# A gated FFN on one Trainium2 core: the down projection moves in front of the up products

## The chip, the core and the metric

The kernel runs on one core of a Trainium2 chip. The metric is the device time of one execution in microseconds (us), from the first to the last instruction and what lies around them. Three executions of the kernel before were timed. One further execution was taken with the hardware profiler, and all rows come from it.

The engines are named as in the profile: PE is TensorE (matrix products, with PEld its weight loads), DVE is VectorE, ACT is ScalarE, POOL is GpSimd, SP is SyncE, which starts DMAs. L1142 is line 1142 of the kernel.

## What is computed

Two layers over x of 8 sequences, 256 tokens and 128 channels. Layer 0 makes its input by masked attention pooling, then a quantised FFN with two layer norms, and is added to x. Layer 1 is a mixture of eight experts and one shared expert, then a dense gated FFN on the mixture, added again. Cut to what matters here:

```python
# layer 0
x = x + L0_ffn(L0_cond(x, ...))            # tanh, softmax, layer norm, GELU, layer norm
# layer 1, mixture
g = einsum('bsd,edf->ebsf', h, Wg)         # "gate", F = 512
u = einsum('bsd,edf->ebsf', h, Wu)         # "up"
outs = einsum('ebsf,efd->ebsd', silu(g) * u, Wd)   # "down"
mixed = (1 - sg) * einsum('be,ebsd->bsd', probs, outs) + sg * shared_expert(h)
# layer 1, FFN on the mixture, hidden size 384
x = x + (silu(mixed @ wg.T) * (mixed @ wu.T)) @ wd.T
```

## The kernel before

The 2048 tokens are cut into four tiles (0 to 3) of 512 tokens. Everything is held with the features on the 128 partitions and the tokens along the free dimension. A weight matrix of layer 1 is cut into pieces of 128 hidden features, and one piece is a **chunk**: gate and up make 128 hidden features of 512 tokens, and down multiplies them back. A tile has 9 experts of 4 chunks, 36 in all. The FFN on the mixture has 3 chunks; those of tile t run inside tile t+1, at places 5, 7 and 8 there, and those of tile 2 at places 36 to 38 of tile 3. Chunks are numbered through, 0 to 155: tile 0 has 0 to 35, tile 1 has 36 to 74, tile 2 has 75 to 113, tile 3 has 114 to 152, and 153 to 155 are the FFN of tile 3. The **place** is the number within the tile: chunk 46 is place 10 of tile 1.

Every fp32 product is made of three: values are split into a high and a low part (`_hi`, `_lo`), and hi*hi, lo*hi and hi*lo are added up in PSUM (`three`, L1140 to L1144).

A chunk g passes through the engines as follows:

- PE: `gate_up(g)` makes gate into `gate_ps[g % 2]` and up into `up_ps[g % 2]`. Gate first waits until SILU g-2 has emptied its bank (`silu_ok`), up until product g-2 has (`prod_ok`).
- ACT: `gate_silu(g)`, L630, reads `gate_ps` and writes `silu`.
- DVE: `multiply(g)`, L937, is silu times `up_ps`; it needs both. This is the **product**.
- ACT: `high(g)`, L624, copies the product to `h_hi`. In ACT's queue it stands at the next place, in front of SILU g+1.
- DVE (L925) or POOL (L531), by a fixed list of places: `low(g)`, product minus `h_hi`, into `h_lo`.
- PE: `down(g)` multiplies `h_hi` and `h_lo` with the down weights into one of two banks of `down_ps`. An expert's four downs share a bank, and the first of the next user waits until DVE has read it (`read_ok`). An expert's down is three matmuls of 512 columns; that of an FFN chunk is twelve of 128.
- DVE: `mix` (L951, L953) reads the bank of a finished expert into the sum, `output` (L966) that of the FFN.

Each engine has its own queue, written out by hand, and takes its instructions in that order. When a down is done is set by the list `DUE` (L118 to L127): at place p all downs up to place p-6 (p-3 in tile 3) must have been issued. Two places are exceptions: from place 10 on everything up to 7 is due, from place 23 on everything up to 21. So four downs are due at place 10, five at place 23, none at places 2 to 5, 11 to 13 and 24 to 27 (tiles 0 to 2), and one at most other places.

Tiles 0 to 2 also carry layer 0 of the next tile. It is cut into slots, `layer0(slot, t)` on every engine, one slot per place (in tile 0 two at the last three places). Behind a chunk's matmuls PE issues the slot's own: L1100 pooling (slot 9), L1106 and L1114 the first product of the FFN (slots 17 to 20; its results z are read by DVE, L867), L1125 transposes (slots 28 to 34; ACT copies them out, L614), L1137 transposes of the finished row x1 (slot 38), which wait for DVE's L915. At slot 22 ACT computes four GELUs (L601). After the last slot of a tile the next tile's `xT_hi` and `xT_lo` are made, and gate of its first chunk waits for them.

The core of PE's loop before:

```python
gate_up(g)
downs(since + 1, DUE[g])
if ahead is not None:
    for slot in slots_at(t, pos):
        layer0(slot, ahead)
```

Of the kernel before, what the change touches and what calls it, by code (L numbers as in the profile page):

```python
# [61 lines left out]
def at_least(eng, sem, value):  # L62

    if isinstance(value, int) and value <= 0:
        return
    eng.wait_ge(sem, value)


def build(nc, x, itok, fside, sgate, c_w1, c_b1, c_v, ln1_g, ln1_b, w1, b1, ln2_g, ln2_b, w2, b2,
          Wg, Wu, Wd, Sg, Su, Sd, w_gate, w_up, w_down, out):  # L70
    B, S, D = x.shape
    A = c_w1.shape[1]
    H = w1.shape[0]
    E, _, F = Wg.shape
    H1 = w_gate.shape[0]
    NX = E + 1
# [22 lines left out]
    def group(g):  # L99
        t = TILE_OF[g]  # L100
        kind, c = SEQ[t][g - BASE[t]]
        return (t, c // FC) if kind == "expert" else (t - 1, "ffn")
# [9 lines left out]
    def bank_free(k):  # L112

        earlier = [q for q in FIRST_OF if BANK[q] == BANK[k] and FIRST_OF[q] < FIRST_OF[k]]
        return TAKEN[max(earlier, key=FIRST_OF.get)] if earlier else 0


    DUE = []  # L118
# [22 lines left out]
    with ExitStack() as ctx:  # L141
# [208 lines left out]
        def low_done(g):  # L350

            mine = sum(by_dve(n) == by_dve(g) for n in range(g + 1))
            return (lo_dve_ok if by_dve(g) else lo_pool_ok), mine

        def slots_at(t, pos):
            return FIRST_SLOTS[pos] if t == 0 else (pos,)
# [17 lines left out]
        def expert_split(eng, e, parts=3):  # L374

            eng.wait_ge(whi_ok, 3 * e + parts)
            eng.wait_ge(wlo_ok, 3 * e + parts)
# [644 lines left out]
        def _(pe):  # L1022
# [117 lines left out]
            def three(dst, w_hi, w_lo, m_hi, m_lo, first, last, shared=False):  # L1140

                pe.matmul(dst, w_hi, m_hi, start=first, stop=False, skip_group_check=shared)  # L1142
                pe.matmul(dst, w_hi, m_lo, start=False, stop=False, skip_group_check=shared)  # L1143
                return pe.matmul(dst, w_lo, m_hi, start=False, stop=last, skip_group_check=shared)  # L1144

            def gate_up(g):
                t = TILE_OF[g]
                kind, c = SEQ[t][g - BASE[t]]
                if kind == "expert":
                    if c == 0:  # L1150
                        pe.wait_ge(xhi_ok, t + 1)
                    if c % FC == 0 and t == 0:
                        expert_split(pe, c // FC, 2)
                    w = [(wx_hi[:, c // FC, a:a + P], wx_lo[:, c // FC, a:a + P])
                         for a in ((c % FC) * P, F + (c % FC) * P)]
                    m = xT_hi[:, :], xT_lo[:, :]
                else:
                    if c == 0:
                        pe.wait_ge(wflo_ok, 1)
                        pe.wait_ge(yhi_ok, group(g)[0] + 1)  # L1160
                        pe.wait_ge(ylo_ok, group(g)[0] + 1)
                    w = [(wf_hi[:, n, c * P:(c + 1) * P], wf_lo[:, n, c * P:(c + 1) * P]) for n in range(2)]
                    m = y_hi[:, :], y_lo[:, :]
                at_least(pe, silu_ok, g - 1)
                if kind == "expert" and c == 0:
                    pe.matmul(gate_ps[:, g % 2, :], w[0][0], m[0], start=True, stop=False)
                    pe.matmul(gate_ps[:, g % 2, :], w[0][1], m[0], start=False, stop=False)
                    pe.wait_ge(xlo_ok, t + 1)
                    pe.matmul(gate_ps[:, g % 2, :], w[0][0], m[1], start=False, stop=True).then_inc(gate_ok, 1)
                else:  # L1170
                    three(gate_ps[:, g % 2, :], *w[0], *m, True, True).then_inc(gate_ok, 1)
                at_least(pe, prod_ok, g - 1)
                three(up_ps[:, g % 2, :], *w[1], *m, True, True).then_inc(up_ok, 1)

            def down(g):
                t = TILE_OF[g]
                kind, c = SEQ[t][g - BASE[t]]
                k = group(g)
                n = g % RING
                pe.wait_ge(hi_ok, g + 1)  # L1180
                pe.wait_ge(*low_done(g))
                if g == FIRST_OF[k]:
                    at_least(pe, read_ok, bank_free(k))
                if kind == "expert":
                    e, f = c // FC, c % FC
                    if f == 0 and t == 0:
                        expert_split(pe, e)
                    a = 2 * F + f * P
                    ins = three(down_ps[:, BANK[k], :], wx_hi[:, e, a:a + P], wx_lo[:, e, a:a + P], h_hi[:, n, :],
                                h_lo[:, n, :], f == 0, f == FC - 1)  # L1190
                else:
                    for j in range(NBLK):
                        ins = three(down_ps[:, BANK[k], j * D:(j + 1) * D], h_hi[:, n, j * P:(j + 1) * P],
                                    h_lo[:, n, j * P:(j + 1) * P], wf_hi[:, 2, c * P:(c + 1) * P],
                                    wf_lo[:, 2, c * P:(c + 1) * P], c == 0 and j == 0, c == GC - 1, shared=True)
                ins.then_inc(down_ok, 1)

            def downs(first, last):
                for g in range(first, last + 1):
                    down(g)  # L1200

            def tile(t, ahead):
                for pos in range(len(SEQ[t])):
                    g = BASE[t] + pos
                    since = DUE[g - 1] if g else -1
                    if t > 0 and pos == 0:
                        downs(since + 1, g - 3)
                        since = g - 3
                    gate_up(g)
                    downs(since + 1, DUE[g])  # L1210
                    if ahead is not None:
                        for slot in slots_at(t, pos):
                            layer0(slot, ahead)
# [21 lines left out]
            for t in range(NT):  # L1235
                tile(t, t + 1 if t + 1 < NT else None)
            downs(DUE[-1] + 1, BASE[NT] - 1)
            for g in range(BASE[NT], CHUNKS):
                gate_up(g)
            downs(BASE[NT], CHUNKS - 1)  # L1240


# [21 lines left out]
```

## Time and profile before

| | us |
|---|---|
| three timed executions | 460.86, 458.19, 460.60 |
| their median | 460.6 |
| the profiled execution | 463.38 |
| its span, first to last instruction | 461.4 |

The profiled execution took 2.0 us beside its span. Its mean granted clock of PE is 0.955 of full speed. A share of busy time is a mean over the whole span; waits are put down to whoever ended them. A matmul's duration in the timeline includes its way through the array, so that the next one starts before it ends: the pace of PE is read from starts.

### The profile page before, as it was taken

To read this page: it belongs to the slowest core of one execution; us is meant where nothing else is said; L and a number is where in the kernel's file an instruction comes from. 1 tells how busy PE (TensorE), PEld (TensorE's weight loads), DVE (VectorE), ACT (ScalarE), POOL (GpSimd) and SP (SyncE) were. 2 spreads that over 40 slices of the span, in tenths; PEclk is the share of its full clock that TensorE was granted. 3 is DMA by queue.
4 is the path that set the end of the run, shared out by engine and by line. 5 is a ranking of instruction groups with operands and counts; after the bars stand their busy time and mean duration, and the time that the engine had idled before them with its cause. 6 is when DMAs were issued, how large, how long until landed. Compare 5 with 4: busy or idle time off the path is not lost.

```text
span 461.4 us, 6106 instructions
## 1 busy us (share of the span) xinstructions
PE 420.7 (91%) x1926; PEld 316.5 (69%) x1926; DVE 309.0 (67%) x637; ACT 284.6 (62%) x490; POOL 181.9 (39%) x198
## 2 busy tenths in 40 slices
PE   5972799999988999999899999999899999999995
PEld 2641566766656767777577767777577888888885
DVE  2889458678997556577886655677886654554553
ACT  5386565768678446477687537477687555555541
POOL 8211333336443532434653532533653145345320
PEclk9987589999989989999999989999999999999996
DMA  8441031011000000000000000000000000000000
GB/s 243 126 137 48 23 91 58 35 50 42 1 1 0 25 0 0 2 23 2 0 0 2 24 0 1 1 23 2 1 1 1 0 1 1 1 0 1 1 23 25
DMA packets 14768, 11.73 MB, mean 25 GB/s; under 512 B 1424, under 2 KB 11920, under 8 KB 14736
## 3 DMA queue, kind: packets, MB, share of 16 engines
q1 hardware_dynamic: 14496, 11.32, 8.2%
q8 instruction: 16, 0.26, 0.2%
q14 instruction: 16, 0.13, 0.1%
q10 hardware_dynamic: 240, 0.02, 0.0%
HBM read 10.28 MB, written 1.05 MB: 25 GB/s over the span
## 4 chain that ended last, share of the span: by engine, by line
PE 53%; ACT 12%; DVE 9%; issue 6%; POOL 2%; ACTq 0%; DVEq 0%
PE down_ps L1142 6%; PE down_ps L1144 6%; PE down_ps L1143 6%; PE gate_ps L1142 6%; PE up_ps L1142 5%; PE up_ps L1144 5%; PE up_ps L1143 5%; PE gate_ps L1143 5%; PE gate_ps L1144 5%; DVE silu L937 5%; ACT silu L630 4%; ACT h_hi L624 3%; ACT hid L605 1%; POOL h_lo L531 1%; DVE lnx L848 1%
## 5 line engine op out<-in xcount | busy, mean ns | idle before, releaser
L531 POOL TENSOR_TENSOR h_lo<-silu,h_hi 128x512 fp32r<-128x512 f32 x102 | 135.2, 1326 | 185.7 <-ACT h_hi L624 185.6
L937 DVE TENSOR_TENSOR silu<-silu,up_ps 128x512 f32<-128x512 f32 x156 | 106.7, 684 | 92.5 <-PE up_ps L1144 63.6
L624 ACT ACTIVATE h_hi<-silu 128x512 fp32r<-128x512 f32 x156 | 98.4, 630 | 113.5 <-DVE silu L937 113.4
L630 ACT ACTIVATE silu<-gate_ps 128x512 f32<-128x512 f32 x156 | 91.6, 587 | 28.4 <-PE gate_ps L1144 20.6
L1142 PE MATMUL up_ps<-xT_hi,wx_hi 128*128 128x512 f32 x144 | 59.9, 416 | 5.4 <-DVE silu L937 5.1
L1142 PE MATMUL gate_ps<-xT_hi,wx_hi 128*128 128x512 f32 x140 | 62.8, 449 | 1.9 <-ACT silu L630 1.9
L1144 PE MATMUL up_ps<-xT_hi,wx_lo 128*128 128x512 f32 x144 | 58.0, 403 | 0.0
L1143 PE MATMUL up_ps<-xT_lo,wx_hi 128*128 128x512 f32 x144 | 58.0, 403 | 0.0
L1142 PE MATMUL down_ps<-h_hi,wx_hi 128*128 128x512 f32 x144 | 57.5, 399 | 0.0
L1143 PE MATMUL down_ps<-h_lo,wx_hi 128*128 128x512 f32 x144 | 56.9, 395 | 0.0
L1144 PE MATMUL down_ps<-h_hi,wx_lo 128*128 128x512 f32 x144 | 56.9, 395 | 0.0
L1144 PE MATMUL gate_ps<-xT_hi,wx_lo 128*128 128x512 f32 x140 | 56.4, 403 | 0.0
L1143 PE MATMUL gate_ps<-xT_lo,wx_hi 128*128 128x512 f32 x140 | 56.3, 402 | 0.0
L925 DVE TENSOR_TENSOR h_lo<-silu,h_hi 128x512 fp32r<-128x512 f32 x54 | 37.2, 689 | 25.6 <-ACT h_hi L624 24.8
L1142 PEld LDWEIGHTS up_ps<-xT_hi,wx_hi 128*128 128x128 f32 x144 | 27.9, 194 | 18.1 <-DVE silu L937 12.3
L1142 PEld LDWEIGHTS gate_ps<-xT_hi,wx_hi 128*128 128x128 f32 x140 | 27.1, 193 | 14.2 <-ACT silu L630 6.6
L1144 PEld LDWEIGHTS up_ps<-xT_hi,wx_lo 128*128 128x128 f32 x144 | 27.9, 194 | 6.7
L1143 PEld LDWEIGHTS up_ps<-xT_lo,wx_hi 128*128 128x128 f32 x144 | 28.0, 194 | 5.8
L1144 PEld LDWEIGHTS down_ps<-h_hi,wx_lo 128*128 128x128 f32 x144 | 27.2, 189 | 6.5
L1143 PEld LDWEIGHTS down_ps<-h_lo,wx_hi 128*128 128x128 f32 x144 | 27.3, 189 | 6.2
L1142 PEld LDWEIGHTS down_ps<-h_hi,wx_hi 128*128 128x128 f32 x144 | 27.2, 189 | 6.2
L1144 PEld LDWEIGHTS gate_ps<-xT_hi,wx_lo 128*128 128x128 f32 x140 | 27.1, 193 | 6.4
(200 smaller groups left out, 628.5 us busy)
## 6 DMA issues: line engine op xcount, KB each, us to landing
stage<-in_L_cond_Wg SPq DMA_DIRECT2D x8, 256.0 KB, 2.9
stage<-in_L_cond_Wu SPq DMA_DIRECT2D x8, 256.0 KB, 2.6
stage<-in_L_cond_Wd SPq DMA_DIRECT2D x8, 256.0 KB, 2.9
xin<-in_x SPq DMA_DIRECT2D x4, 256.0 KB, 2.8
out<-x_all SPq DMA_DIRECT2D x4, 256.0 KB, 2.2
x_all<-in_L_ffn_w SPq DMA_DIRECT2D x2, 256.0 KB, 3.5
b_bc<-in_L_ffn_b SPq DMA_DIRECT2D x1, 256.0 KB, 4.8
g_bc<-in_L_ffn_ln_g SPq DMA_DIRECT2D x1, 256.0 KB, 4.5
```

The costliest lines, as they stand in the source:

```text
L531: pool.tensor_tensor(h_lo[:, g % RING, :], prod[:, g % 3, :], h_hi[:, g % RING, :].bitcast(F32), ALU.subtract).then_inc(lo_pool_ok, 1)
L605: act.activation(hid[:, j, :], hid[:, j, :], ACT.Identity, bias=magic[:, 0:1], scale=am2[:, 2, j:j + 1]).then_inc(q2f_ok, 1)
L624: act.activation(h_hi[:, g % RING, :], prod[:, g % 3, :], ACT.Copy).then_inc(hi_ok, 1)
L630: act.activation(silu[:, g % 3, :], gate_ps[:, g % 2, :], ACT.Silu).then_inc(silu_ok, 1)
L848: ins = dve.scalar_tensor_tensor(out=lnx[:, j, :], in0=lnx[:, j, :], scalar=a1[:, j:j + 1], in1=be1_bc[:, :], op0=ALU.mult, op1=ALU.add)
L925: dve.tensor_tensor(h_lo[:, g % RING, :], prod[:, g % 3, :], h_hi[:, g % RING, :].bitcast(F32), ALU.subtract).then_inc(lo_dve_ok, 1)
L937: dve.tensor_tensor(prod[:, g % 3, :], silu[:, g % 3, :], up_ps[:, g % 2, :], ALU.mult)\
L1142: pe.matmul(dst, w_hi, m_hi, start=first, stop=False, skip_group_check=shared)
L1143: pe.matmul(dst, w_hi, m_lo, start=False, stop=False, skip_group_check=shared)
L1144: return pe.matmul(dst, w_lo, m_hi, start=False, stop=last, skip_group_check=shared)
```

## The change

`gate_up` is given the numbers of the downs that are due and issues them itself, between gate and up. The caller no longer issues them behind it. The downs at the very start of a tile, those in front of chunk 153 and those at the end stay where they are, and so do all other engines' queues, buffers and semaphores.

```diff
-            def gate_up(g):
+            def gate_up(g, between):
...
                     three(gate_ps[:, g % 2, :], *w[0], *m, True, True).then_inc(gate_ok, 1)
+                for n in between:
+                    down(n)
                 at_least(pe, prod_ok, g - 1)
                 three(up_ps[:, g % 2, :], *w[1], *m, True, True).then_inc(up_ok, 1)
...
-                    gate_up(g)
-                    downs(since + 1, DUE[g])
+                    gate_up(g, range(since + 1, DUE[g] + 1))
...
             for g in range(BASE[NT], CHUNKS):
-                gate_up(g)
+                gate_up(g, ())
```

PE's queue at place 10 of tile 1 (chunk 46) before; `wf_hi` marks the down of an FFN chunk, `wx_hi` a product of an expert, and the waits are semaphores:

```order
L1142 MATMUL gate_ps<-xT_hi,wx_hi 128x512 [waits silu_ok]
L1143 MATMUL gate_ps<-xT_lo,wx_hi 128x512
L1144 MATMUL gate_ps<-xT_hi,wx_lo 128x512
L1142 MATMUL up_ps<-xT_hi,wx_hi 128x512 [waits prod_ok]
L1143 MATMUL up_ps<-xT_lo,wx_hi 128x512
L1144 MATMUL up_ps<-xT_hi,wx_lo 128x512
L1142 MATMUL down_ps<-h_hi,wx_hi 128x512 [waits read_ok,lo_pool_ok,hi_ok]
L1143 MATMUL down_ps<-h_lo,wx_hi 128x512
L1144 MATMUL down_ps<-h_hi,wx_lo 128x512
L1142 MATMUL down_ps<-wf_hi,h_hi 128x128 [waits read_ok,lo_pool_ok,hi_ok]
```

The same place now, its beginning:

```order
L1142 MATMUL gate_ps<-xT_hi,wx_hi 128x512 [waits silu_ok]
L1143 MATMUL gate_ps<-xT_lo,wx_hi 128x512
L1144 MATMUL gate_ps<-xT_hi,wx_lo 128x512
L1142 MATMUL down_ps<-h_hi,wx_hi 128x512 [waits read_ok,lo_pool_ok,hi_ok]
L1143 MATMUL down_ps<-h_lo,wx_hi 128x512
L1144 MATMUL down_ps<-h_hi,wx_lo 128x512
L1142 MATMUL down_ps<-wf_hi,h_hi 128x128 [waits read_ok,lo_pool_ok,hi_ok]
```

And the same place now, its end, behind the last of the four downs:

```order
L1144 MATMUL down_ps<-wf_hi,h_lo 128x128
L1142 MATMUL up_ps<-xT_hi,wx_hi 128x512 [waits prod_ok]
L1143 MATMUL up_ps<-xT_lo,wx_hi 128x512
L1144 MATMUL up_ps<-xT_hi,wx_lo 128x512
L1142 MATMUL gate_ps<-xT_hi,wx_hi 128x512 [waits silu_ok]
```

The three up matmuls of chunk 46 moved behind 30 matmuls of four downs, the second of which waits for `read_ok`.

PE's queue at the last place of tile 0 (chunk 35) before, from the last gate matmul on; L1137 is the transposes of x1:

```order
L1144 MATMUL gate_ps<-xT_hi,wx_lo 128x512
L1142 MATMUL up_ps<-xT_hi,wx_hi 128x512 [waits prod_ok]
L1143 MATMUL up_ps<-xT_lo,wx_hi 128x512
L1144 MATMUL up_ps<-xT_hi,wx_lo 128x512
L1142 MATMUL down_ps<-h_hi,wx_hi 128x512 [waits lo_pool_ok,hi_ok]
L1143 MATMUL down_ps<-h_lo,wx_hi 128x512
L1144 MATMUL down_ps<-h_hi,wx_lo 128x512
L1137 MATMUL bank_b<-ident,lnx 128x128 [waits x1_ok] x4
```

The same place now:

```order
L1144 MATMUL gate_ps<-xT_hi,wx_lo 128x512
L1142 MATMUL down_ps<-h_hi,wx_hi 128x512 [waits lo_pool_ok,hi_ok]
L1143 MATMUL down_ps<-h_lo,wx_hi 128x512
L1144 MATMUL down_ps<-h_hi,wx_lo 128x512
L1142 MATMUL up_ps<-xT_hi,wx_hi 128x512 [waits prod_ok]
L1143 MATMUL up_ps<-xT_lo,wx_hi 128x512
L1144 MATMUL up_ps<-xT_hi,wx_lo 128x512
L1137 MATMUL bank_b<-ident,lnx 128x128 [waits x1_ok] x4
```

Here one down changed its place with up: the down stood between up and the transposes, and now up stands directly in front of them.

## Rows read from the trace of the kernel before

**Rows 1.** The page's head: the span, and each engine's busy time and share.
```profile
span 461.4 us, 6106 instructions
...
PE 420.7 (91%) x1926; PEld 316.5 (69%) x1926; DVE 309.0 (67%) x637; ACT 284.6 (62%) x490; POOL 181.9 (39%) x198
```

**Rows 2.** Windows, tile 3: stretch, its length, busy us (instructions) of PE, PEld, DVE, ACT, POOL; granted clock; DMA.
```profile
380.00:440.00 60.00, 60.00 (x260) 48.65 (x259) 30.32 (x51) 34.78 (x58) 26.67 (x21) 1.00 0.00 1
```

**Rows 3.** PE's waits over the span: total us, times, longest us.
```profile
PE up_ps L1142 <- DVE silu L937: 5.1, 5, 2.4
```

**Rows 4.** Timeline of PE, tile 1, places 10 and 11: start us, us, instruction, [idle before <-releaser].
```profile
186.12 0.40 PE L1142 MATMUL down_ps<-h_hi,wx_hi 128*128 128x512 f32 x1
...
187.59 0.30 PE L1142 MATMUL down_ps<-wf_hi,h_hi 128*128 128x128 f32 x1 [0.61 <-DVE acc L951]
...
190.98 0.45 PE L1142 MATMUL gate_ps<-xT_hi,wx_hi 128*128 128x512 f32 x1
...
192.20 0.40 PE L1144 MATMUL up_ps<-xT_hi,wx_lo 128*128 128x512 f32 x1
```

**Rows 5.** Timeline of DVE, tile 1: products of chunks 46, 47, 56 and 57.
```profile
187.84 0.69 DVE L937 TENSOR_TENSOR silu<-silu,up_ps 128x512 f32<-128x512 f32 x1 [0.40 <-ACT silu L630]
...
192.70 0.69 DVE L937 TENSOR_TENSOR silu<-silu,up_ps 128x512 f32<-128x512 f32 x1 [3.04 <-PE up_ps L1144]
...
212.03 0.69 DVE L937 TENSOR_TENSOR silu<-silu,up_ps 128x512 f32<-128x512 f32 x1 [0.52 <-ACT silu L630]
...
214.08 0.68 DVE L937 TENSOR_TENSOR silu<-silu,up_ps 128x512 f32<-128x512 f32 x1
```

**Rows 6.** Timeline of ACT, tile 1: SILU 47, h_hi 47, SILU 48.
```profile
191.94 0.60 ACT L630 ACTIVATE silu<-gate_ps 128x512 f32<-128x512 f32 x1 [2.74 <-PE gate_ps L1144]
193.42 0.63 ACT L624 ACTIVATE h_hi<-silu 128x512 fp32r<-128x512 f32 x1 [0.89 <-DVE silu L937]
193.96 0.58 ACT L630 ACTIVATE silu<-gate_ps 128x512 f32<-128x512 f32 x1
```

**Rows 7.** Timeline of PE, tile 1: the last up matmuls of chunks 56 and 57.
```profile
211.15 0.39 PE L1144 MATMUL up_ps<-xT_hi,wx_lo 128*128 128x512 f32 x1
...
213.47 0.39 PE L1144 MATMUL up_ps<-xT_hi,wx_lo 128*128 128x512 f32 x1
```

**Rows 8.** Timeline of PE, tile 1, place 30: transposes of layer 0.
```profile
237.03 0.38 PE L1125 MATMUL bank_b<-ident_bf,q 128*128 128x128 bf16 x4 [0.44 <-ACT q2T L614]
```

**Rows 9.** Timeline of PE, tile 0: gate 11, last up of chunk 21, transposes at its end.
```profile
87.88 0.40 PE L1142 MATMUL gate_ps<-xT_hi,wx_hi 128*128 128x512 f32 x1
...
112.18 0.39 PE L1144 MATMUL up_ps<-xT_hi,wx_lo 128*128 128x512 f32 x1
...
152.55 1.10 PE L1137 MATMUL bank_b<-ident,lnx 128*128 128x128 f32 x4 [0.41 <-DVE lnx L915]
```

**Rows 10.** Timeline of DVE, tile 0: products of chunks 10 and 21.
```profile
86.95 0.68 DVE L937 TENSOR_TENSOR silu<-silu,up_ps 128x512 f32<-128x512 f32 x1
...
112.67 0.69 DVE L937 TENSOR_TENSOR silu<-silu,up_ps 128x512 f32<-128x512 f32 x1
```

**Rows 11.** Timeline of PE, the end of tile 1: transposes of x1.
```profile
255.60 0.60 PE L1137 MATMUL bank_b<-ident,lnx 128*128 128x128 f32 x4
```

**Rows 12.** Timeline of DVE, the end of tile 1: the last residual step.
```profile
253.72 1.12 DVE L915 SCALAR_TENSOR_TENSOR lnx<-bank_a,rs,xin 128x128 f32<-128x128 f32 x4
```

**Rows 13.** Timeline of PE, the end of tile 3: first matmul of its last down.
```profile
445.03 0.27 PE L1142 MATMUL down_ps<-wf_hi,h_hi 128*128 128x128 f32 x1
```

**Rows 14.** Timeline of POOL, the end of tile 3: h_lo of chunk 152.
```profile
443.40 1.28 POOL L531 TENSOR_TENSOR h_lo<-silu,h_hi 128x512 fp32r<-128x512 f32 x1 [2.89 <-ACT h_hi L624]
```

**Rows 15.** Windows of 2 us in tiles 0 and 1, columns as in rows 2.
```profile
126.00:128.00 2.00, 0.35 (x2) 0.00 (x0) 2.00 (x2) 0.00 (x0) 1.57 (x1) 1.00 0.00 0
...
130.00:132.00 2.00, 1.99 (x5) 1.61 (x6) 2.00 (x4) 1.97 (x4) 0.74 (x1) 0.50 0.00 0
...
186.00:188.00 2.00, 1.39 (x9) 0.89 (x8) 1.60 (x4) 1.12 (x2) 0.60 (x1) 1.00 0.00 0
```

## The prediction

> **What bounds the kernel now.** I read the page first: the span is 461.4 us and TensorE (PE) is busy for 91% of it [rows 1]. A mean over stages says little, so next came the windows. In tile 3, which has no layer 0 beside it, PE is busy 60.00 us of 60 [rows 2]: there a chunk costs its nine matmuls, and no order of these can be faster or slower. What the change can move lies in tiles 0 to 2. Third, the list of PE's waits: "up" waits for the product of two chunks earlier only 5 times, 5.1 us in all, the longest 2.4 us [rows 3]. Last, the timelines of tiles 0 and 1, engine by engine. There a second chain runs beside PE and for long stretches decides more than it: SILU on ScalarE (ACT), product on VectorE (DVE), h_hi on ACT, and only then the next SILU, because ACT takes them in that order. Rows 6 show the step: h_hi at 193.42, the next SILU at 193.96. From place 11 to about place 30 of a tile DVE and ACT also carry the next tile's layer norms, rounding and GELU in the same in-order queues, and this chain is the late one. What shows it: at place 30 PE stands still and waits for a copy by ACT, until 237.03 [rows 8]. So between places 11 and 30 a delay of the chain is a delay of the tile, and a gap of PE is not.
>
> **Part 1: the order inside a chunk.** Gate, down, up in place of gate, up, down: the same 1926 matmuls and weight loads, none added. Three 512-column matmuls take about 0.7 us (the starts 190.98 and 192.20 of rows 4 are five matmuls apart). "Up" ends 0.7 us later in its chunk for each down put in front of it. I cost this at nothing where the product starts well behind "up" and has the chain as its cover. Where the product follows straight on "up" and something hangs on it, it costs 0.7 us. Every other down waits for an h_lo three or six places old, so none of them is late by being 0.7 us earlier, except at the end (part 5).
>
> **Part 2: place 10, where four downs are due at once.** This is the main term. In tile 1 (chunk 46) PE ran gate, up, and then from 186.12 the four downs, with a stall in front of the second until 187.59, when DVE had freed the bank [rows 4]; gate 47 began at 190.98. "Up" was early, so product 46 ran at 187.84 [rows 5], under the downs. Now "up" stands behind the downs. They begin 0.7 us sooner, but the second still waits for the same DVE step, so they end at 190.98 as before, and "up" 46 runs from 190.98 to about 191.9 (the step from 190.98 to 192.20, less two starts of 0.23, plus 0.4 for the last one). Chunk 47 shows the lag from the last "up" matmul to the product: 192.20 + 0.40 = 192.60, product at 192.70 [rows 4, 5]. So product 46 comes at 192.0, over 4 us late, and ends at 192.7. Now the chain must be walked: h_hi 46 begins at 192.75, SILU 47 0.54 us behind it at 193.3 (it began at 191.94) [rows 6], it ends at 193.9, and product 47 starts at 193.9, where it started at 192.70 [rows 5]: **1.2 us late**. PE itself is only 0.7 us late, and at places 11 to 13 no down is due, so it catches up with the chain, not the reverse. DVE's layer norm work of place 10 now also sits behind product 46, but it is over when SILU 47 is. Tile 2 repeats tile 1. In tile 0 no stall is in it: the downs end at 87.88, "up" takes 0.7, product 10 starts at about 88.15 in place of 86.95 [rows 9, 10]: again 1.2. So 1.2 us in each of three tiles.
>
> **Part 3: places 20 and 21, where PE nearly catches the chain.** In tile 1 product 56 started at 212.03 and its last "up" matmul at 211.15; product 57 at 214.08 and its "up" at 213.47 [rows 5, 7]: slack of 0.5 and 0.2 us behind the end of "up". PE's z matmuls of places 18 and 19 read what ACT and DVE make, which is 1.2 late, and had about 0.1 us to spare, so I estimate PE itself at 1.1 late there; with the order's 0.7 "up" is 1.8 late. Product 57: 213.47 + 0.4 + 1.8 + 0.1 = 215.8, or 1.7 late: **0.5 us more**. In tile 0 product 21 followed straight on "up" (112.18 + 0.39 = 112.57, product at 112.67) [rows 9, 10], so 1.2 + 0.7 = 1.9: **0.7 us more**. GELU on ACT follows it, and from there the chain runs undisturbed to the copy that PE waits for at the end of the stretch.
>
> **Part 4: the end of a tile.** Product 35 of tile 0 feeds the last residual step on DVE, and PE waited for that already: its transposes at 152.55 come after 0.41 us of idle time [rows 9]. "Up" is 0.7 later, hence **0.7 us**. In tiles 1 and 2 the same DVE step ended at 253.72 + 1.12 = 254.84 and PE came at 255.60 [rows 11, 12]: 0.76 us of cover, which 0.7 just fits. I take 0; with the cover gone it is at most 0.7 in each.
>
> **Part 5: the end of tile 3.** The last down of tile 3 began at 445.03 and its h_lo on GpSimd (POOL) ended at 443.40 + 1.28 = 444.68 [rows 13, 14]: cover 0.35. Product 152 is 0.7 later and PE is not, so the down waits **0.4 us**. Chunks 153 to 155 have nothing in between and stay.
>
> **The gain.** Where "up" waited for a product with a down due behind it, the down now fills the wait: of the 5.1 us, 2.4 at a place without a down (27 of tile 0) stay, so at most 2.7 us of PE's waiting goes. All of it lies where the chain, not PE, is late, or ahead of a place where PE waits for ACT anyway, so I take 0.
>
> **Sum.** Tile 0: 1.2 + 0.7 + 0.7 = 2.6. Tiles 1 and 2: 1.2 + 0.5 = 1.7 each. End: 0.4. Together 6.4 us. The span goes from 461.4 to 467.8, and the profiled execution from 463.4 (2.0 around the span) to 469.8. The three timed runs have a median of 460.6, 2.8 under that; added there it gives **467.0 us**, 1.4% slower. The main term's ends: 0, if the chain finds slack I did not see, and about 4 us per tile, the whole delay of product 46, if nothing of it were caught up. I take 1.2, the walk along the rows: product 47 had 3.04 us of idle DVE time in front of it [rows 5], which swallows the rest.
>
> **A stall and the clock.** At place 10 PE's stall becomes 0.7 us longer. Rows: in tile 0 PE was busy only 0.35 of 2 us from 126, and from 130 to 132 its clock was granted at 0.50, which is 1.2 of 2.4 GHz; from 186 to 188, with this stall in it, it was busy 1.39 of 2 and the clock stayed at 1.00 [rows 15]. I take nothing for it. The Trainium skill (TensorE: Matmul & The Clock Gate, "HAM oscillation — how this bites in real kernels") describes kernels in which waits between bursts of matmuls lower the clock again and again; by that the longer stall would cost more than its length, which is the third rival. The trace agrees for the long stall at 126 us and not for the shorter one at 186.
>
> **Rivals.** (a) *The chain has slack*, and only parts 4 and 5 are left: 0.7 + 0.4 = 1.1, 461.7 us. For it: PE is the engine that is busy 91%. Against: PE waits for ACT at 237.03 in spite of it. (b) *PE sets the pace after all, and the hidden waits are the result*: this is the other side. The places are 14 and 15, where "up" waits with a down due; the price is the 2.7 us above, 457.9 us. It decides if product 47 is not late, so that PE's shorter path shows. For it: the waits are real [rows 3]. Against: four downs now stand before "up" at place 10. (c) *The clock falls at place 10* of tiles 1 and 2: a spell like that of 130 us, 2 us of which the row shows at half the clock, costs about its own length, some 2 us each, so 6.4 + 4 = 10.4, 471.0 us. For it: at 126 us it did. Against: the stall is 1.5 us, not 2.4. (d) *The change doesn't do what it says*: the order of PE's instructions shows that it does, and that 138 downs move past an "up".
>
> **How the numbers follow.** Main case 0.66, alone within 464.5 to 469.5; (a) or something between it and the main case 0.18; (b) 0.05; (c) 0.11. The range is 462.3 to 471.0: it leaves out (b) and the lower half of (a). One per cent, 4.6 us, is about what a measurement of this kernel can tell from no change. Slower by over 1% is (c) and nine tenths of the main case with a little of (a): 0.73. Within 1%: 0.24, from (a), (b) and the rest of the main case. Faster by over 1% would take more than all the waits that can be hidden: 0.03.
>
> **What would show it.** Right: in tile 1, counted from gate 46, PE's second down still released by DVE, product 46 about 4 us and product 47 about 1.2 us later against it; at place 21 the product straight behind "up"; in tile 0 a longer idle time before the transposes at the tile's end; tile 3 at the same pace; a stall in front of the last down of tile 3. Tiles 0, 1 and 2 longer by about 2.6, 1.7 and 1.7 us from first gate to first gate. Wrong: SILU 47 not later against gate 46, PE's waits for DVE before "up" gone and the tiles shorter, or a stretch at 0.50 in tiles 1 and 2 that was not there.

## The result, and the profile after

The changed kernel takes 470.87 us (467.93 to 472.29, 4 runs) against 460.73 us for the kernel before (4 runs, of which three are those shown ahead): a ratio of 1.023, 95% interval 1.0194 to 1.0266. The forecast was 467.0, range 462.3 to 471.0; 1.023 times the 460.6 us that it started from is 471.2, just above that range. In three later sets of runs the same kernel came to 1.0221 (1.0178 to 1.0264), 1.0158 (1.0107 to 1.0208) and 1.0201 (1.0158 to 1.0244). The direction holds in all four sets. The size varies, in part with TensorE's clock, as the experiments show.

The page's head, which answers to [rows 1]:

```profile
span 468.5 us, 6102 instructions
...
PE 423.1 (90%) x1922; PEld 317.3 (68%) x1926; DVE 309.2 (66%) x637; ACT 280.7 (60%) x490; POOL 181.2 (39%) x198
```

Two lines of PE's waits over the span, the first answering to [rows 3]:

```profile
PE up_ps L1142 <- DVE silu L937: 4.2, 4, 2.4
...
PE down_ps L1142 <- DVE acc L951: 2.6, 2, 1.3
```

A window of tile 3, as in [rows 2]:

```profile
390.00:450.00 60.00, 60.00 (x264) 48.78 (x263) 30.74 (x52) 31.84 (x58) 27.20 (x21) 1.00 0.00 1
```

The span grew by 7.1 us. Tile 3 has its old pace. What "up" waits for products fell by only 0.9 us, and the waits of downs for DVE's mix have a longest of 1.3 us.

Place 10 of tile 1 on PE, from the timeline: the stalled second down, the last matmul of up 46, gate 47. It answers to [rows 4].

```profile
188.81 0.30 PE L1142 MATMUL down_ps<-wf_hi,h_hi 128*128 128x128 f32 x1 [1.31 <-DVE acc L951]
...
192.73 0.39 PE L1144 MATMUL up_ps<-xT_hi,wx_lo 128*128 128x512 f32 x1
192.96 0.39 PE L1142 MATMUL gate_ps<-xT_hi,wx_hi 128*128 128x512 f32 x1
```

DVE's products 46, 47, 56 and 57, answering to [rows 5]:

```profile
193.22 0.69 DVE L937 TENSOR_TENSOR silu<-silu,up_ps 128x512 f32<-128x512 f32 x1 [4.56 <-PE up_ps L1144]
...
195.10 0.69 DVE L937 TENSOR_TENSOR silu<-silu,up_ps 128x512 f32<-128x512 f32 x1
...
214.78 0.69 DVE L937 TENSOR_TENSOR silu<-silu,up_ps 128x512 f32<-128x512 f32 x1 [0.86 <-PE up_ps L1144]
...
217.10 0.69 DVE L937 TENSOR_TENSOR silu<-silu,up_ps 128x512 f32<-128x512 f32 x1 [0.19 <-PE up_ps L1144]
```

ACT's h_hi 46 and SILU 47, answering to [rows 6]:

```profile
193.95 0.63 ACT L624 ACTIVATE h_hi<-silu 128x512 fp32r<-128x512 f32 x1 [4.92 <-DVE silu L937]
194.48 0.58 ACT L630 ACTIVATE silu<-gate_ps 128x512 f32<-128x512 f32 x1
```

Gate 46 stands 1.21 us later than before (185.85 against 184.64). Less that, product 46 is at 192.0, SILU 47 at 193.27 and product 47 at 193.89: the forecast's 192.0, 193.3 and 193.9. Products 56 and 57 now wait for "up".

PE at the ends of tiles 0, 1 and 3: the transposes (the first answers to [rows 9], the second to [rows 11]) and the last down of tile 3 [rows 13].

```profile
155.02 1.10 PE L1137 MATMUL bank_b<-ident,lnx 128*128 128x128 f32 x4 [1.11 <-DVE lnx L915]
...
258.63 0.60 PE L1137 MATMUL bank_b<-ident,lnx 128*128 128x128 f32 x4
...
452.18 0.30 PE L1142 MATMUL down_ps<-wf_hi,h_hi 128*128 128x128 f32 x1 [0.33 <-POOL h_lo L531]
```

The wait at the end of tile 0 went from 0.41 to 1.11 us, at the end of tile 1 there is still none, and the last down of tile 3 waits 0.33 us. So far all is as forecast. What follows is not. It is place 10 of tile 2, the second down first:

```profile
292.50 0.30 PE L1142 MATMUL down_ps<-wf_hi,h_hi 128*128 128x128 f32 x1 [1.31 <-DVE acc L951]
```

The windows there (columns as in [rows 2]):

```profile
292.00:294.00 2.00, 1.50 (x13) 1.53 (x14) 0.35 (x1) 0.71 (x2) 1.28 (x1) 1.00 0.03 8
294.00:296.00 2.00, 2.00 (x11) 1.82 (x10) 0.00 (x0) 0.00 (x0) 0.00 (x0) 0.61 0.00 0
296.00:298.00 2.00, 2.00 (x9) 1.90 (x9) 0.00 (x0) 0.00 (x0) 0.00 (x0) 0.50 0.00 0
298.00:300.00 2.00, 2.00 (x6) 1.52 (x6) 1.10 (x5) 0.41 (x1) 0.00 (x0) 0.50 0.00 0
```

The stall ends at 292.50. At 294.46, 2.0 us later, the clock falls to 0.50, the lower of its two levels (1.2 of 2.4 GHz), and stays there for 6.8 us, while downs and "up" 85 run and DVE and ACT stand idle waiting for that "up". Such a stretch at 0.50 is called a **spell** below.

The account of the 7.1 us, by the first gate of each tile (before 52.78, 156.28, 258.84, 361.54, 446.37; after 54.34, 158.76, 261.86, 368.20, 453.55). "Walk" is how much later the products come against the tile's own gates, added up over the places that the prediction names. The rest is put down to spells where the table says so; the numbers are rounded.

| stretch | longer by | walk | rest |
|---|---|---|---|
| ahead of tile 0 | 1.6 | 0 | 1.6: no cause shown; both profiles have the same 3.4 and 17.1 us at 0.50 there |
| tile 0 | 0.9 | 2.6 | -1.7: the spell at place 4 of before is missing |
| tile 1 | 0.5 | 1.8 | -1.3: likewise |
| tile 2 | 3.6 | 1.8 | 1.8: 2.6 by the new spell, less 0.8 by a cheaper one at place 4 |
| tile 3 and end | 0.4 | 0.5 | -0.1 |
| sum | 7.1 | 6.7 | 0.4 |

The timed medians differ by 10.1 us, not by 7.1. The profiled execution of the kernel before was 2.7 us above its median, with a spell at place 4 in each of tiles 0 to 2, and that of the changed kernel was 0.6 us below its own. So the two profiles by themselves understate the change.

### The profile page after: what moved, and what is told of

Its sections match the earlier page's. It is cut to its first block, busy times and chain, and to the rows that moved or that the text cites. A ratio compares the mean times of both kernels' runs of the same rounds, so it can differ in the third digit from the quotient of the medians.

```text
span 468.5 us, 6102 instructions
## 1 busy us (share of the span) xinstructions
PE 423.1 (90%) x1922; PEld 317.3 (68%) x1926; DVE 309.2 (66%) x637; ACT 280.7 (60%) x490; POOL 181.2 (39%) x198
## 4 chain that ended last, share of the span: by engine, by line
PE 50%; DVE 16%; ACT 15%; issue 12%; POOL 5%; POOLq 0%; another core or an unknown queue 0%; ACTq 0%; DVEq 0%
PE down_ps L1142 6%; PE down_ps L1144 6%; DVE silu L937 6%; PE down_ps L1143 5%; PE gate_ps L1142 5%; PE up_ps L1142 5%; PE up_ps L1144 5%; PE up_ps L1143 5%; PE gate_ps L1143 4%; PE gate_ps L1144 4%; ACT silu L630 4%; ACT h_hi L624 3%; ACT hid L605 2%; POOL h_lo L531 2%; ACT L630 1%
## 5 line engine op out<-in xcount | busy, mean ns | idle before, releaser
L630 ACT ACTIVATE silu<-gate_ps 128x512 f32<-128x512 f32 x156 | 90.8, 582 | 17.9 <-PE gate_ps L1144 10.1
```

Source lines behind the costliest of these rows:

```text
L630: act.activation(silu[:, g % 3, :], gate_ps[:, g % 2, :], ACT.Silu).then_inc(silu_ok, 1)
```

## The experiments

Theory 1: the walk by places is what the change costs, and what the times show over it is TensorE's clock, which falls at the longer stall at place 10. The rivals are that the walk is too short somewhere, and that the clock's part is chance or stands elsewhere.

**How far one kernel differs from itself.** Both kernels, run again.

> The kernel before, unchanged, run again: it says how far two profiles and two sets of times of one kernel differ, and at which places its clock falls. In the profile shown the clock stood at 0.50 for 3.4 us at place 4 of tiles 0, 1 and 2 (from 65.05, 167.45 and 269.85) and at place 27 of tile 0 (129.91). Theory 1 (the clock is the part of the change in time that the walk along the chain lacks): between two executions the places of these spells differ, and the tile lengths differ by the spells alone, 1.2 to 1.4 us for each. Theory 2 (the clock does the same in each execution, and the walk is too short somewhere): the same four spells at the same places, and tile lengths within 0.1 us of 103.50, 102.56, 102.70 and 84.83. Time against the kernel before: 1.000, within 0.3%.

Measured: 460.34 us, 1.003 (1.0004 to 1.0056). One program against itself thus gave an interval that leaves out 1, so a difference of 0.3% shows nothing here. The profiled span was 455.1 us instead of 461.4. At place 4 of tile 0 the first profile had a window at 0.50:

```profile
66.00:68.00 2.00, 2.00 (x6) 1.60 (x5) 0.00 (x0) 0.98 (x2) 0.80 (x2) 0.50 0.29 112
```

In the second profile it shows 1.00, and in tile 1 the spell is there again:

```profile
66.00:68.00 2.00, 2.00 (x10) 1.65 (x9) 1.71 (x4) 1.62 (x5) 0.36 (x2) 1.00 0.00 0
166.00:168.00 2.00, 2.00 (x7) 1.56 (x6) 0.18 (x1) 0.60 (x1) 0.93 (x2) 0.56 0.00 0
```

Tiles 0 and 2, which lost their spells at place 4, are 1.6 and 1.4 us shorter, and tile 3 is the same. This agrees with theory 1: two executions of one kernel differ mainly by where the clock falls.

> The changed kernel, unchanged, run again. In its first profile the span was 468.5: of 7.1 us more than before, the chain's own delays (product against gate, place by place) come to about 6.7, and the clock's spells to about 0.4 in sum, because a spell of 6.8 us at place 10 of tile 2 cost 2.6 us, while spells at place 4 of tiles 0 and 1, which the kernel before had, were missing. Theory 1 (clock): the chain's delays are the same again to 0.1 us (places 10, 20 and 21, the ends of tile 0 and tile 3), and what is over them is spells, which may stand at place 10 of tiles 1 or 2; the time in 5 rounds is 1.017 to 1.026 of before. Theory 2 (the walk is too short somewhere): a further delay of some 3 us shows in every profile at one place at full clock.

Measured: 469.16 us, 1.0221; the walk place by place within 0.1 us (2.6, 1.8, 1.8, 0.5), and again a spell of 6.8 us at place 10 of tile 2, which costs 2.6 us. This is what theory 1 said.

**Place 10 undone, and place 10 alone** (for the latter `early = t < 3 and pos == 10`).

```diff
+                    early = t == 3 or pos != 10
-                    gate_up(g, range(since + 1, DUE[g] + 1))
+                    gate_up(g, range(since + 1, DUE[g] + 1) if early else ())
+                    if not early:
+                        downs(since + 1, DUE[g])
```

> The changed kernel, but the four downs of place 10 in tiles 0 to 2 stand behind the up products again, as before; everything else stays moved. Theory 1 (the walk's main term is place 10, 1.2 us a tile, and the clock falls there on top): 3.6 us of the walk go, and the spells at place 10 with them; left are 0.7 + 0.5 + 0.5 for places 20 and 21, 0.7 for the end of tile 0 and 0.5 for the end of tile 3, together 2.9 us, so a ratio of 1.004 to 1.009 to before. Rival (place 10 matters only for the chain, and the clock falls elsewhere as well): 10 less 3.6, that is 6.5 us, 1.014. Rival (slack behind place 10 takes it): as the changed kernel, 1.022.

Measured: 462.77 us, 1.0084 (1.0051 to 1.0117). Left in the profile are 0.70 + 0.61 + 0.61 at places 20 and 21, 0.71 at the end of tile 0 and 0.51 at that of tile 3: 3.1 us, and nothing at place 10, where the stall is as short as before:

```profile
184.71 0.30 PE L1142 MATMUL down_ps<-wf_hi,h_hi 128*128 128x128 f32 x1 [0.62 <-DVE acc L951]
```

This is what theory 1 said. The profile also has a spell of 6.8 us at place 4 of tile 2, which costs some 2.0 us (the tile takes 103.9 against 101.3 in the second profile of before, and 0.6 of that is walk). A spell of that length thus does not need the longer stall.

> The kernel before with one thing of the change: at place 10 of tiles 0 to 2 the four downs stand ahead of the up products; all other downs stay behind. Theory 1 (place 10 costs 1.2 us of the chain in each tile, and the clock falls at its longer stall in tiles 1 and 2): the product of place 11 comes 1.1 to 1.3 us later against gate 10 of its tile in each tile, nothing is added at places 20 and 21 and at the ends, and by the difference that six filling matmuls made (469.16 less 464.71, 4.5 us) the clock adds about that: 3.6 + 4.5 = 8 us, a ratio of 1.014 to 1.019. Rival (walk alone; the clock falls only when the rest is moved too): 3.6 us, 1.006 to 1.010.

Measured: 464.31 us, 1.0103 (1.0064 to 1.0143). In the profile the product of place 11 is 1.1, 1.2 and 1.2 us later against gate 10, which is the walk's main term. The stall is as long as in the changed kernel, yet no spell followed it; PE's row in tile 2:

```profile
289.01 0.30 PE L1142 MATMUL down_ps<-wf_hi,h_hi 128*128 128x128 f32 x1 [1.31 <-DVE acc L951]
```

The windows around it:

```profile
288.00:290.00 2.00, 0.99 (x9) 1.02 (x10) 0.87 (x3) 1.12 (x2) 1.18 (x1) 1.00 0.00 0
290.00:292.00 2.00, 2.00 (x17) 1.87 (x16) 0.00 (x0) 0.00 (x0) 0.09 (x1) 1.00 0.03 8
292.00:294.00 2.00, 2.00 (x13) 1.73 (x12) 0.56 (x1) 0.00 (x0) 0.00 (x0) 1.00 0.00 0
```

Theory 1's 1.014 to 1.019 was too high; the time is nearer to the walk alone, as the rival had it. The stall by itself does not settle whether the clock falls.

**The stall filled.** PE multiplies while it would wait, in tiles 1 and 2, or with `t == 2` in tile 2 alone; the walk stays.

```diff
-                for n in between:
+                for i, n in enumerate(between):
+                    if i == 1 and len(between) == 4 and t > 0:
+                        at_least(pe, prod_ok, g - 1)
+                        for _ in range(6):
+                            pe.matmul(up_ps[:, g % 2, :], w[1][0], m[0], start=True, stop=True)
                     down(n)
```

> The changed kernel with six more matmuls of 512 columns at place 10 of tiles 1 and 2, in the wait between the first and the second of the four downs; they write to the bank of up, which the up product then overwrites, and nothing reads them. They take 6 x 0.23 = 1.4 us of the 1.3 us in which PE stood still (291.19 to 292.50 in tile 2), so the chain is where it was to 0.1 us. Theory 1 (the stall at place 10 lowers the clock in some executions): no spell at 0.50 at place 10 in the profile, the chain's delays as in the changed kernel, and the time 1 to 3 us under the changed kernel's, 1.015 to 1.020 of before. Rival (the clock has no part in the times): as the changed kernel, 1.021 to 1.024.

Measured: 464.71 us, 1.0127 (1.0092 to 1.0163), 4.5 us under the changed kernel beside it. In tile 2 the six matmuls take the place of the idle time, by PE's timeline:

```profile
291.65 1.54 PE L1176 MATMUL up_ps<-xT_hi,wx_hi 128*128 128x512 f32 x6
293.12 0.30 PE L1142 MATMUL down_ps<-wf_hi,h_hi 128*128 128x128 f32 x1
```

Behind them the windows keep their clock:

```profile
292.00:294.00 2.00, 2.00 (x14) 1.55 (x13) 0.98 (x3) 1.12 (x2) 1.07 (x1) 1.00 0.00 0
294.00:296.00 2.00, 2.00 (x17) 1.87 (x16) 0.00 (x0) 0.00 (x0) 0.21 (x1) 1.00 0.03 8
296.00:298.00 2.00, 2.00 (x14) 1.74 (x13) 0.46 (x1) 0.00 (x0) 0.00 (x0) 1.00 0.00 0
```

The rival that the clock has no part in the times is out. The gain is over the 1 to 3 us that theory 1 gave it.

> The changed kernel with the six filling matmuls at place 10 of tile 2 alone; tile 1 keeps its stall. Theory 1 as the prediction's third rival had it (the clock falls at place 10 in tile 1 and in tile 2, some 2 us each): half of the 4.5 us goes, 466.9 us or 1.016 to 1.019 of before, and in some executions tile 1 has its spell. Rival (it falls in tile 2 alone, where both profiles of the changed kernel have it): all of it goes, 464.7 us, 1.012 to 1.015. Rival (the filling works by something other than the clock at its place): as the changed kernel, 1.021.

Measured: 463.75 us, 1.0087 (1.0056 to 1.0117), which is below the range of every theory given. Of these it is nearest to the rival: filling tile 2 alone does all of it. No profile of any kernel here has a spell at place 10 of tile 1.

> Control: the changed kernel with the same six filling matmuls in tile 2, but at place 13, ahead of its up product, where TensorE does not stand still and the product comes 2.7 us after up, so that 1.4 us more of TensorE are covered. Theory 1 (the filling works by taking the place of a wait): nothing changes, the spell at place 10 of tile 2 stays, 1.019 to 1.026 of before. Rival (any added matmul in tile 2 shifts the clock's spells): faster than the changed kernel by 2 us or more, 1.010 to 1.018.

Measured: 468.21 us, 1.0197 (1.0153 to 1.0241), with the spell at place 10 of tile 2:

```profile
292.00:294.00 2.00, 2.00 (x11) 1.91 (x10) 0.00 (x0) 0.00 (x0) 0.00 (x0) 0.50 0.00 0
```

The same work at a place without a wait gains nothing. It even delays the chain by 0.8 us more, 0.7 by place 19 and 0.1 at place 20, which I had not expected.

**The places that cost nothing.** The line replaces the one with `early` above; the lines around it are the same.

```diff
+                    early = not (t < 3 and pos in (10, 20, 21) or t == 0 and pos >= 34 or t == 3 and pos == 38)
```

> The changed kernel with the downs behind the up products again at the places that the walk charges: 10, 20 and 21 of tiles 0 to 2, 34 and 35 of tile 0, 38 of tile 3. All other downs (about 125) stay ahead of up. Theory 1 (those places carry the whole cost, and the hidden waits are worth nothing): the tiles as before but for the clock's spells, no place with a chain delay above 0.2 us, ratio 0.996 to 1.004. Rival b of the prediction (the waits of up for a product, now filled with a down, are a gain): up to 2.7 us under before, 0.993 to 0.997. Rival (every moved down costs a little): 3 us and more above before, 1.006 or more.

Measured: 458.61 us, 0.9993 (0.9965 to 1.0021). PE's waits of "up" are as short as in the changed kernel:

```profile
PE up_ps L1142 <- DVE silu L937: 4.2, 4, 2.4
```

This is what theory 1 said: the other moves cost nothing that shows, and the hidden waits earn at most little. By the interval that is at most some 1.6 us, where rival (b) had 2.7. Tile 0, which has no spell at place 4 here nor in the second profile of before, is 0.2 us shorter. Only the end of tile 3 keeps 0.4 us, because "up" of the places ahead of its last is late there.

**The wait at place 3 filled.**

```diff
                     if ahead is not None:
+                        if pos == 3:
+                            at_least(pe, silu_ok, g)
+                            for _ in range(3):
+                                pe.matmul(gate_ps[:, (g + 1) % 2, :], wx_hi[:, 0, 0:P], xT_hi[:, :],
+                                          start=True, stop=True)
                         for slot in slots_at(t, pos):
```

> The kernel before with three more matmuls of 512 columns at the end of place 3 of tiles 0 to 2, where PE waits 0.54 us for the tanh of layer 0 on ScalarE ahead of its thin matmuls; they write to the bank that the next gate product overwrites, and nothing reads them. They take 0.7 us, so 0.15 us a tile is added, 0.5 us in all. In the two profiles of the kernel before, a spell of 3.4 us at 0.50 at places 3 and 4 came three times and once, and cost 0.6 to 1.3 us each. Theory 1 (clock: a wait next to thin work lowers it, and filling the wait keeps it up): no spell at places 3 and 4 in the profile, 1 to 3 us faster by the times, ratio 0.993 to 0.998. Rival (the thin matmuls lower it, not the wait): spells as before, ratio 1.000 to 1.002.

Measured: 457.90 us, 0.9951 (0.9929 to 0.9973), and 458.71 us, 0.9975 (0.9952 to 0.9998) in a second set. The second difference is no larger than that of one program against itself above; together they point to a gain of a quarter to a half per cent. No spell stands at place 4 in either profile. The first one's windows there, in tiles 0 and 1:

```profile
66.00:68.00 2.00, 2.00 (x10) 1.63 (x9) 1.53 (x3) 1.62 (x4) 0.36 (x2) 1.00 0.02 5
166.00:168.00 2.00, 2.00 (x10) 1.60 (x10) 0.49 (x1) 0.60 (x1) 1.16 (x2) 1.00 0.00 0
```

This agrees with theory 1. Tile 1 is 0.5 us shorter than in the second profile of before, which has a spell there.

> The changed kernel with the three filling matmuls at place 3 of tiles 0 to 2 that made the kernel before 0.5% faster; nothing at place 10. Theory 1 (the extra loss stands at place 10): the spells at place 4 go, those at place 10 of tile 2 stay; as much faster than the changed kernel as the kernel before was by the same matmuls, 2 us, so 1.016 to 1.020 of before. Rival (the spell at place 10 of tile 2 is a late effect of the one at place 4, which delays TensorE there by 3 us): with place 4 filled the one at place 10 goes as well, 1.010 to 1.015.

Measured: 465.52 us, 1.0121 (1.0067 to 1.0175), no spell at places 4 and 10 in the profile. This fits the rival, but the next run takes the weight from it.

**The changed kernel a third and a fourth time.**

> The changed kernel, unchanged, as the common measure for the three runs beside it. Theory 1 (a walk of 6.7 us, and the clock at place 10 of tile 2 on top): a ratio of 1.019 to 1.026 again, the chain's delays as in the two profiles of it, and the spell at place 10 of tile 2 in the profile as in those two. Rival (the spell there was chance): no spell at place 10 in this profile, and a time near 1.015.

Measured: 466.53 us, 1.0158. The walk is as ever; the stall in tile 2 is 1.30 us, and behind it the clock stays up, without any filling:

```profile
290.00:292.00 2.00, 1.54 (x13) 1.57 (x14) 0.31 (x1) 0.68 (x2) 1.28 (x1) 1.00 0.03 8
292.00:294.00 2.00, 2.00 (x16) 1.88 (x16) 0.00 (x0) 0.00 (x0) 0.00 (x0) 1.00 0.00 0
294.00:296.00 2.00, 2.00 (x10) 1.60 (x9) 1.09 (x5) 0.40 (x1) 0.00 (x0) 1.00 0.00 0
```

So the spell comes in some executions only, as the rival here had it.

> The changed kernel, unchanged, beside the three below. Its times so far were 470.9, 469.2 and 466.5 us, and its profiles had the spell at place 10 of tile 2 in the first two and not in the third. Theory 1 (the spell comes in some executions and not in others): the single times spread over 464 to 472, and a profile with the spell has tile 2 at 106.2 us, one without it at 103.5. Rival (the spread is the start and the end of the program alone): tile 2 at 106.2 in any case.

Measured: 468.73 us (465.75 to 472.08), 1.0201; tile 2 takes 106.5 us (103.6 in the third), and the spell is back:

```profile
290.00:292.00 2.00, 2.00 (x15) 1.86 (x16) 0.00 (x0) 0.12 (x1) 0.99 (x1) 0.91 0.04 8
292.00:294.00 2.00, 2.00 (x11) 1.91 (x9) 0.00 (x0) 0.00 (x0) 0.00 (x0) 0.50 0.00 0
```

> Place 10 of tile 2 filled, as before, now beside the changed kernel on the same chip. Theory 1: no spell at place 10 of tile 2, and the time under that of the changed kernel by up to 2.6 us times the share of executions that have the spell: 0 to 3 us. Rival (the 4 to 5 us between them on the earlier chip were the filling's): 4 us or more under it.

Measured: 465.70 us, 1.0135 (1.0101 to 1.0168), 3.0 us under the changed kernel, with tile 2 at 103.8 us and no spell at its place 10. This is what theory 1 said, at the upper edge of its range.

**Both kernels without spells in tiles 1 and 2**: the changed kernel with places 3 and 10 filled, against the kernel before with place 3 filled. In the first set the two were measured on different chips.

> The changed kernel with both fillings: three matmuls at place 3 of tiles 0 to 2, six at place 10 of tiles 1 and 2. Against the kernel before with place 3 filled (457.9 us, 0.9951) it has only the walk left: with 6.7 us of it 464.6 us, a ratio of 1.008 to 1.012 to the kernel before. Theory 1: so, with no spell in tiles 1 and 2 in the profile. Rival (the walk is longer than the places show, and the filling hid it by chance): 1.015 or more.

Measured: 466.24 us, 1.0138 (1.0096 to 1.0181): over the 1.008 to 1.012 that I gave, though no spell is left in tiles 1 and 2.

> The kernel before with place 3 filled, again, as the clean measure of before: 0.993 to 0.998 of before, no spell at places 3 and 4.

> The changed kernel with places 3 and 10 filled, beside the kernel before with place 3 filled: no spell in tiles 1 and 2 in either, so the difference of the two is the walk. Theory 1: 6.7 us, within 1 us, by the medians. Rival (the walk is longer than the places show): 8.5 us or more, as the two sets taken on different chips gave (1.0138 against 0.9951).

Measured side by side: 458.71 and 466.54 us, a difference of 7.8 by the medians and 7.5 by the means, so the medians are just over the theory's bound of 7.7, the means within it, and both under the rival's 8.5. The profiles divide it. From SILU 0 to SILU 153 they take 389.1 and 395.3 us, so 6.2 us, which is the walk (tile 3 of this profile of before ran 0.3 us slower throughout, as tile 3 did in the changed kernel's third profile). From there to the end they take 12.0 and 13.2 us, so 1.2 us, and there the clock fell 4 us sooner ahead of the program's end. That last part does not need the change: in the profiles of the two unfilled kernels this stretch is 12.0 or 13.7 to 14.1 us, and each kernel has both. How often it is long in either is not shown.

## Why the prediction was wrong

- **Main term, place 10: right.** It is 1.1 and 1.2 us where 1.2 was said, in every profile with the change at place 10, except in tile 2 where a spell adds its own 2.6 to 2.7. Undone and done alone it goes and comes. Two steps on the way are written wrongly, though their results were used and measured: "less two starts" must be three (with two the sum is 192.1), and in tile 0 it is downs and "up" together that end at 87.88. The 1.5 us of stall in rival (c) is 1.3 by the prediction's own 0.6 + 0.7.
- **Places 20 and 21: right, a little small.** They add 0.7 to 0.8 in tile 0 (forecast 0.7) and 0.6 in tiles 1 and 2 (forecast 0.5). The delay begins one product earlier, with 0.33 at product 56 and 0.28 at 57.
- **Ends of tiles: right.** The end costs 0.7 in tile 0; in tiles 1 and 2 none, with 0.1 of the 0.76 us of cover left (the residual step ended at 257.41 + 1.12 = 258.53, PE came at 258.63); at the end of tile 3 it is 0.5 for 0.4.
- **The gain of the hidden waits: right at 0**, within the 1.6 us that the run with only the covered downs moved leaves open.
- **The sum of the walk: 6.7 for 6.4.** The third set, 7.1 us above the kernel before, is close to the main case.
- **The step that failed** is "A stall and the clock": "I take nothing for it". The clock fell behind that longer stall in tile 2 in three of four profiles of the changed kernel, and each time the tile took 2.6 to 2.9 us more than in the one profile of it without the spell. One row in which the clock had stayed up through a stall of 0.6 us [rows 15] does not say that it stays up through 1.3 us. A stretch at 0.50 that was not there is also what the prediction named as a sign that it is wrong. Rival (c) had the mechanism. Its place was half wrong (tile 2 alone, not 1 and 2), and its price of 2 us came near by luck: it took a spell to cost about its own length, and a spell of 6.8 us cost 2.6 to 2.9. Of the 3.7 us by which the medians of the first set exceed the forecast change, the walk's shortfall is 0.3, and the spell is the only other part that the change is shown to bring.

The sets agree with that by a second number, the mean granted clock of their timed runs, in which every stretch at 0.50 counts, wherever it stands: 0.954, 0.956 and 0.957 for the three sets with ratios of 1.020 to 1.023, and 0.967 for the one with 1.0158; the kernel before has 0.963 to 0.965 in its sets. Where the clock was no worse than before's, little more than the walk is left (466.53 less 459.42 is 7.1).

The Trainium skill ("TensorE: Matmul & The Clock Gate", "HAM oscillation — how this bites in real kernels") describes the clock lost again and again in waits between bursts of matmuls, and advises to arrange the loop so that the engine stays at its faster clock. The waits in its example are for DMA and last 3 to 5 us. The runs agree in kind, with a shorter wait: a stall of 1.3 us, for DVE, cost up to 2.9 us more behind it in some executions, and filling it brought that back.

What decides whether the clock falls stays open. The stall in tile 2 was 1.30 to 1.32 us in seven profiles, and a spell followed in four of them, 1.7 to 2.0 us behind the stall's end; in the five profiles with the stall filled none did. All four also had a spell at place 4 of tile 2 with PE late behind it, but one of the three without (the third set's) had that too. Nor is it shown how much of the 4.5 us between the first pair of filled and unfilled was the spell: the profiles give it 2.6, the side-by-side run 3.0, and the time ahead of tile 0 differed by 4 us among the profiles, for which no cause is shown.

## What to carry to other kernels

When two engines share the pace, put first what the late chain waits for: a matmul that fills PE's wait is worth nothing if the chain's "up" then stands behind it, and it brings a loss where several are due at once in front of that "up" (four at place 10, which cost 1.1 us in tile 0 too, where none of them stalled). Price a lengthened TensorE stall with its clock as well, as a chance and not as zero, and profile the same kernel several times before taking a spell for a property of the change. Where a wait can't be avoided, cheap matmuls into a bank that is about to be overwritten can keep the clock up.

## What I had not expected of the hardware

Two profiles of the very same program differed by 6.3 us (461.4 and 455.1), and nearly all of it stands in parts in which the granted clock was 0.50 in one of them alone, or at other moments in the other: tile 0 1.6, tile 1 0.7, tile 2 1.4, the end 2.1. And with 0.7 us of useless matmuls at place 3 of tiles 0 to 2 the kernel before came out 0.25 and 0.49% faster in two sets. In both profiles of it the clock no longer fell at the thin matmuls behind that place, where it fell three times and once in the two profiles without them.
